# The norm ahead of the L0 attention moves into the attention stage, and five engines clear the semaphores

**Profile.** How to read it: one execution, slowest core, us unless ns; L and a number is a source line. 1 busy time by engine, 2 the same in 40 slices (tenths; PEclk the granted TensorE clock), 3 DMA queues, 4 the chain that set the end, 5 groups by cost and what they waited for, 6 DMA issues and landing times. The chain is left out here.

```text
span 4164.0 us, 67834 instructions
## 1 busy us (share of the span) xinstructions
PE 3558.8 (85%) x21732; PEld 2241.5 (54%) x21732; DVE 2689.8 (65%) x5492; ACT 2254.6 (54%) x5175; POOL 2053.9 (49%) x1987
## 2 busy tenths in 40 slices
PE   5799997999979998899999567677799798796996
PEld 2466674666756666656667334355677232573331
DVE  3577685777757776667768445466465586665783
ACT  1556555665546555555555343555344476784664
POOL 0688666888558894588847111044232011471111
PEclk8899998999989999999999788789899798997897
DMA  0211121111211111111102000011000000110000
GB/s 21 65 37 39 27 91 51 38 37 29 85 55 39 36 37 58 72 40 37 37 23 100 34 9 0 18 73 68 23 1 1 30 7 7 63 61 19 6 7 15
DMA packets 72341, 155.63 MB, mean 37 GB/s; under 512 B 27200, under 2 KB 28480, under 8 KB 64192
## 3 DMA queue, kind: packets, MB, share of 16 engines
q1 hardware_dynamic: 72000, 151.40, 11.8%
HBM read 90.65 MB, written 1.97 MB: 22 GB/s over the span
## 5 line engine op out<-in xcount | busy, mean ns | idle before, releaser
L481 POOL TENSOR_TENSOR by_head<-by_head,small 128x128 f32<-128x128 f32 (+3 forms) x1024 | 781.8, 794 | 149.2 <-DVE small L510 148.2
L438 ACT ACTIVATE by_head<-psum,small 128x128 f32<-128x128 f32 (+3 forms) x1024 | 534.7, 532 | 454.0 <-DVE small L506 454.0
L1298 PE MATMUL psum<-h_parts,w_parts 128*128 128x512 f32 x1920 | 507.1, 395 | 25.1 <-DVE tmp L1489 12.8
L506 DVE TENSOR_REDUCE small<-psum 128x1 f32<-128x128 f32 (+3 forms) x1024 | 429.2, 479 | 79.5 <-PE psum L363 77.4
L1298 PEld LDWEIGHTS psum<-h_parts,w_parts 128*128 128x128 f32 x1920 | 361.6, 190 | 109.1 <-issue 13.5
L800 DVE TENSOR_REDUCE tmp<-psum 128x1 f32<-128x512 f32 x512 | 326.2, 680 | 101.3 <-PE psum L663 101.0
L373 PE MATMUL psum<-const,by_head 128*128 128x128 f32 x2560 | 374.6, 275 | 10.1 <-ACT gates L445 7.1
L373 PEld LDWEIGHTS psum<-const,by_head 128*128 128x128 f32 x2560 | 293.8, 141 | 158.5 <-issue 134.4
L746 ACT ACTIVATE by_head<-psum 128x512 f32<-128x512 f32 x512 | 284.4, 601 | 162.5 <-PE psum L673 160.6
L1570 POOL TENSOR_TENSOR parts<-tmp,parts 128x512 fp32r<-128x512 f32 x144 | 193.7, 1345 | 335.4 <-ACT parts L1380 335.2
L358 PE MATMUL psum<-big,p 64*128 64x128 f32 (+3 forms) x2048 | 350.6, 460 | 5.2 <-ACT by_head L438 2.9
(11 more groups left out here) (306 smaller groups left out, 7085.2 us busy)
## 6 DMA issues: line engine op xcount, KB each, us to landing
tmp<-tmp SPq DMA_DIRECT2D x768, 64.0 KB, 2.0
gates<-gates_by_expert SPq DMA_DIRECT2D x39, 1024.0 KB, 5.8
w<-l0f_experts_dram SPq DMA_DIRECT2D x32, 384.0 KB, 3.2
by_head<-gates_by_expert SPq DMA_DIRECT2D x10, 1024.0 KB, 5.8
w<-l0f_attn_dram SPq DMA_DIRECT2D x4, 1408.0 KB, 7.7
h<-x SPq DMA_DIRECT2D x20, 256.0 KB, 2.3
w<-l2f_experts_dram SPq DMA_DIRECT2D x8, 514.5 KB, 3.7
w<-l1f_experts_dram SPq DMA_DIRECT2D x9, 448.0 KB, 3.5
```

Source lines behind the costliest of these rows:

```text
L438: nc.scalar.activation(probs(u), s_bank(u), ACT.Exp, bias=neg_max(u), accum_out=row_sum(u))\
L481: nc.gpsimd.tensor_tensor(probs(u), probs(u), row_inv(u).to_broadcast([P, width(u // 2)]), ALU.mult)\
L506: nc.vector.tensor_reduce(neg_max(u), s_bank(u), AX.X, ALU.max, negate=True).then_inc(s["max_done"], 1)
L1298: ins = nc.tensor.matmul(bank, w_part(a, slot, name, f), values(b), start=first and i == 0, stop=last and i == 2)
```

**Old kernel.**

- median of 3 runs: 4182.99 us (4167.46 to 4183.32)
- profiled execution: 4165.74 us
- its span: 4164.0 us, 67834 instructions
- granted TensorE clock, mean: 0.918
- PE busy: 3558.8 us (85%)
- DVE busy: 2689.8 us (65%)
- ACT busy: 2254.6 us (54%)
- POOL busy: 2053.9 us (49%)

**Task.**

```python
def _rms(x, w):
    return x * jax.lax.rsqrt(jnp.mean(x * x, axis=-1, keepdims=True) + EPS) * w
...
q = (x @ wq).reshape(b, s, NH, HD).transpose(0, 2, 1, 3)      # 16 heads of 64
k = (x @ wk).reshape(b, s, NKV, HD).transpose(0, 2, 1, 3)     # 4 heads
v = (x @ wv).reshape(b, s, NKV, HD).transpose(0, 2, 1, 3)
q = q * c + _rot_half(q) * sn
k = k * c + _rot_half(k) * sn
scores = jnp.einsum('bhqd,bhkd->bhqk', q, k) / jnp.sqrt(jnp.asarray(HD, x.dtype))
attn = jax.nn.softmax(scores + causal_bias, axis=-1)
out = jnp.einsum('bhqk,bhkd->bhqd', attn, v)
```

**Modification.** The L0 loop no longer calls `norm_stage`. `paired_softmax_stage` takes the layer's columns and weights and loads them itself. On each engine it opens with the norm's steps: the squares and the results go to `by_head` instead of `tmp2` and `tmp3`, and ACT takes logarithm and exponential over two pieces at once, each 128 x 1024. The first products of the attention wait for the norm of their own batch (`normed`) and for the weights (`weights_in`). TensorE does eight products of constants ahead of the norm's products and six behind them (`keep_clock`), into the bank `o_bank`, where nothing reads them. The stage has 37 semaphores in place of 29, and the norm's 11 fall away. At the end of every stage of the kernel the semaphores are cleared in turn by POOL, DVE, ACT, PE and SP instead of by POOL alone.

```diff
-        for sem in sems.values():
-            nc.gpsimd.sem_clear(sem)
+        engines = (nc.gpsimd, nc.vector, nc.scalar, nc.tensor, nc.sync)
+        for i, sem in enumerate(sems.values()):
+            engines[i % len(engines)].sem_clear(sem)
         nc.all_engine_barrier()
...
-def paired_softmax_stage(nc, m):
+def paired_softmax_stage(nc, m, columns, weights):
...
+    squares = lambda b: m.by_head[:, b, :]
+    rstd, rstd_pair = (lambda b: m.by_head[:, 4 + b, :]), (lambda i: m.by_head[:, 4 + 2 * i:6 + 2 * i, :])
+    norm_weight = m.cols[:, 0:1]
...
         @block.sync
         def _(sp):
+            sp.dma_start(m.cols[:, 0:2], columns).then_inc(s["columns_in"], 16)
+            sp.dma_start(flat[:, 0:GQ_COLS], weights).then_inc(s["weights_in"], 16)
...
             def use_work(what, n):
                 wait_work_free(pe, what, n)
+                if what != "y":
+                    pe.wait_ge(s["normed"], (n if what[0] == "v" else batch(n)) + 1)
...
                 if p >= 2:
                     pe.wait_ge(s["exp_done"], 2 * p - 2)
+                else:
+                    pe.wait_ge(s["log_ready"], 2)
...
+            def keep_clock(n):
+                for _ in range(n):
+                    nc.tensor.matmul(o_bank[:, 0:256], m.ident_bf[:], m.const_bf[:], start=True, stop=True)
+
+            keep_clock(8)
+            for b in range(B):
+                pe.wait_ge(s["squared"], b + 1)
+                nc.tensor.matmul(m.psum[:, b, :], m.mean_w[:], squares(b), start=True, stop=True)\
+                    .then_inc(s["var_ready"], 1)
+            keep_clock(6)
+            pe.wait_ge(s["weights_in"], 16)
             for what in first_uses:
                 use_work(what, 0)
...
+            for b in range(B):
+                act.wait_ge(s["clipped"], b + 1)
+                nc.scalar.activation(squares(b), x(b), ACT.Square).then_inc(s["squared"], 1)
+            for i in range(2):
+                act.wait_ge(s["var_ready"], 2 * i + 2)
+                nc.scalar.activation(rstd_pair(i), m.psum[:, 2 * i:2 * i + 2, :], ACT.Ln, bias=m.eps[1e-5])\
+                    .then_inc(s["log_ready"], 1)
+                act.wait_ge(s["log_ready"], i + 1)
+                nc.scalar.activation(rstd_pair(i), rstd_pair(i), ACT.Exp, scale=-0.5).then_inc(s["rstd_ready"], 1)
             for what in first_uses:
                 copy_work(what, 0)
...
+            for b in range(B):
+                nc.vector.tensor_scalar(x(b), x(b), 100.0, -100.0, ALU.min, ALU.max).then_inc(s["clipped"], 1)
+            dve.wait_ge(s["clipped"], B)
+            dve.wait_ge(s["columns_in"], 16)
+            for b in range(B):
+                dve.wait_ge(s["rstd_ready"], b // 2 + 1)
+                nc.vector.scalar_tensor_tensor(h(b), x(b), norm_weight, rstd(b), ALU.mult, ALU.mult)\
+                    .then_inc(s["normed"], 1)
             for i in range(3):
                 take_cos(i, 0)
...
-
-                norm_stage(nc, m, m.x, m.h, 1e-5, rms=True, weight=m.cols[:, 0:1], clip=100.0,
-                           loads=[(m.cols[:, 0:2], flat(a["l0f_ln"], layer)),
-                                  (m.w[:].rearrange("p a b -> p (a b)")[:, 0:GQ_COLS], flat(a["l0f_attn"], layer))])
-                paired_softmax_stage(nc, m)
+                paired_softmax_stage(nc, m, flat(a["l0f_ln"], layer), flat(a["l0f_attn"], layer))
```

More of the change, by code:

```diff
@@ L302, in paired_softmax_stage @@
     uses = [(what, 0) for what in first_uses] + [use for d in order for place in range(2) for use in work_at(d, place)]
-    with stage(nc, "work_ps raw_k raw_q0 raw_q1 turned_k turned_q0 turned_q1 cos_k cos_q0 cos_q1 "
+    with stage(nc, "columns_in weights_in clipped squared var_ready log_ready rstd_ready normed work_ps raw_k raw_q0 raw_q1 turned_k turned_q0 turned_q1 cos_k cos_q0 cos_q1 "
                    "sin_k sin_q0 sin_q1 k_done q0_done q1_done v0_done v1_done s_ready max_done exp_done inv_done "
```

**Forecast.** Each L0 layer's start was taken as bound by a chain of single instructions, barriers and clears. 12 us for the norm and 24 us for the clears, 36 us off the profiled 4166 us, gave 4142 us, range 4118 to 4166 us.

**Outcome.** The kernel now needs 1.4% less time.

| | before | after | ratio (95% interval) |
|---|---|---|---|
| median, first comparison | 4183.15 us (4 runs) | 4116.73 us (4107.18 to 4125.95, 4 runs) | 0.9856 [0.9831, 0.9881] |
| median, second comparison | 4169.53 us (7 runs) | 4110.72 us (4106.93 to 4127.65, 4 runs) | 0.9873 [0.9839, 0.9907] |
| profiled execution, span | 4164.0 us | 4119.6 us | |
| granted TensorE clock, mean | 0.918 | 0.926 | |
| clears, first to last of each stage, in sum | 53.0 us | 20.0 us | |

The account below looks back on a forecast made before the run.

Parts of the forecast that it names:

- 24 us for the clears: Stage ends: 749 POOL clears of 44 ns, 33 us, become a fifth of 737, some 7 us; about 24 us gained.
- 12 us for the norm: Start of the four L0 layers: moving the norm into the attention stage saves 3 us a layer, 12 us in all.
- the other engines clear at POOL's pace: Stage ends: the condition under which dealing the clears out to five engines gives about 24 us.
- some tenths of a us from the products of constants: L0 layer starts: products of constants may add some tenths through the clock, beside the 12 us for four layers.
- part of the clears would hide behind other delays: Stage starts: 7.3 us lie between POOL's end and the clip, of which 41 clears explain only 1.8 us.
- The norm's chain: L0 layer start, clip to copy of k: 12.3 us; the copy comes at about 671.5 instead of 674.4 us.
- The danger named: Stage starts bound by something the clears overlap, and eight late products of constants delaying the norm's means: ends near 4185 us.

**Why the prediction had the direction and the main cause right, and the sum too small.**

The change was forecast to take 36 us off the profiled execution, and a little more off the median: 4142 us, where the kernel before stood at 4183 us. It took off 53 to 60 us in two comparisons, to 4117 and 4111 us, 1 and 7 us under the 4118 us at which the stated range begins (by the two ratios, the 4183 us become 4123 and 4130 us). The main cause of the outcome is the clears: with them alone dealt out to five engines, and the norm where it was, the kernel was 41 us (27 to 54) faster, and in the trace the time in which no engine works fell by 30.9 us. The norm's move alone, with POOL clearing everything, was worth 22 us (13 to 30). Both terms of the sum, 24 us for the clears and 12 us for the norm, pointed the right way and were too small.

- The term that was mis-sized most is that of the clears. It took 749 clears of 44 ns, the length of one record, as 33 us before and a fifth of them, 7 us, after; less 2 us that it counted with the norm, that made 24 us. The clears follow each other every 70 ns: the 41 of one stage take 2.88 us from first to last, and all of them took 53.0 us before. After the change they took 20.0 us and not 7, because TensorE, which does a fifth of them, starts one only every 117 ns; that the other engines clear at POOL's pace was a condition of the forecast and did not hold. Without the 3.0 us of the norm stage the fall is 30 us. That it comes so near to 24 us is partly luck: 20 us too little before and 13 us too little after took each other back. With every clear by POOL done twice the kernel took 47 us longer, 63 ns for each of 749. The record's length is not the price of an instruction in a row of them; the distance of the starts is.
- TensorE's clock came into the forecast only as some tenths of a us from the products of constants. It also moved with the pauses, to both sides. With the clears dealt out, a norm behind an attention stage became 2.5 us shorter where its clears shrank by 1.5 us, and its granted clock rose from 0.70 to 0.82; an experts' stage of L0 worked 2.5 us longer behind a shorter pause, at 0.96 instead of 0.97. By the mean granted clocks of the spans (0.918, 0.922 with the clears alone, 0.926 with the whole change) the time at the low clock, half of the high one, fell from about 683 to 645 and 610 us. With the clears alone the time with an engine at work did not fall at all (3978.6 and 3979.0 us), so this is not a gain of that size.
- The forecast allowed that part of the clears would hide behind other delays at the start of a stage. That was right above all at one place. At the jump back of the L0 loop 3.1 to 3.9 us lie between the last clear and the first instruction of the next layer, where 0.45 us lie when the same stage ends the loop. There the pause shrank by 0.9 to 1.8 us, though 1.9 us of clears fell away. The Trainium skill, on the page "Runtime: NRT & Kernel Launch", section "Instruction fetch mechanics", says that a taken branch whose target is not in the current two-page window waits until a DMA has fetched the target's page. The trace agrees: in each of these three pauses before the change four packets of the kind `instruction` move, and none where the loop ends, and TensorE's branch lasts 3.57 to 4.07 us there against 0.08 us.
- The norm's chain was read rightly. The forecast was 3 us a layer from the norm's first instruction, DVE's clip, to ACT's copy of the attention's first product, k; it was 3.3 us on average (13.2 to 9.9 us). DVE no longer waits for the weights, logarithm and exponential over 1024 columns took 1.11 and 1.06 us where 1.2 us were estimated, and the first product came 8.9 us behind the clip where 8.2 us were expected. Counted to the end of the attention, the norm's move alone gained 15.1 us in the trace, where 12 us were forecast; the experts' stages behind it gave 9.8 us back in the same trace, which the forecast did not have.
- That the products of constants add some tenths of a us fits the trace: without them the attention stages took 0.4 to 0.6 us a layer longer. In the medians it does not show: without them the kernel took 4108.67 us, ratio 0.9841, against 0.9856 and 0.9873 with them. The products for k, q0 and q1 ran at the high clock in both cases. What had let it fall before, a pause of 3.9 to 4.3 us between the norm's last product and the first of the attention, was down to 0.5 to 1.6 us.
- The danger named, that the eight products of constants ahead of the norm's start late and push its means back, did not come in the layer read: they ended at 664.28 us, and the mean's product started at 664.40 us, when the squares were there.
- Not forecast: the experts' stages of L0 gave back 3.7 us in the trace of the whole change, although the pause before them is 1.0 to 1.2 us shorter in each layer. In the first layer, for one, their first twelve products took 4.58 instead of 3.00 us. With the clears alone, which leaves their own work as it was, they took 640.0 us in sum against 637.1 us before. This points to the clock at another moment of the stage; it was not tried by itself.

**What to carry to other kernels.**

Look at the time between the last instruction of a stage and the first of the next one: the page counts nothing there as busy, and a kernel of 47 stages lost some 52 us in it to clears by a single engine. Price a row of small sequencer instructions by the distance of their starts, on each engine that is to do them, not by the length of their records. Before adding products of constants to hold TensorE's clock, take the pause away that lets it fall, and then measure whether they still earn enough.

**What the runs showed of the hardware.**

- In a row of semaphore clears POOL starts one every 70 ns, with a record of 44 ns; SP every 58 ns (record 25), ACT every 70 (41), DVE every 84 (54) and PE every 117 ns (56). Five engines side by side clear 41 semaphores in 1.0 us where POOL takes 2.88 us, and PE is the last to end.
- At the jump back of the L0 loop TensorE's branch lasted 3.57 to 4.07 us, where the loop ends 0.08 us.
- One attention stage near the end of the kernel, whose code is the same in all the kernels run, took 297 to 315 us in their seven profiles. That is 18 us, as much as most of the differences sought here, so two single traces cannot be compared by their spans.
